# Slot and page one-hots of a two-layer mixture-of-experts kernel, compared choice by choice against a scalar per partition, with the token numbers multiplied into the slots' one-hots

## The edit

The two compares of a tile, each over all choices at once with both inputs as tensors (one of them a broadcast), become one `tensor_scalar` per choice, whose compared number is a scalar per partition. The slot compare multiplies its result with the tile's token number, a second scalar per partition. So `token_pages`, its buffer and its semaphore go, and TensorE reads the page one-hots themselves. The page one-hots of a choice get an even width (39 becomes 40).

```diff
+        OH_PAGES = tuple(n_ + n_ % 2 for n_ in PAGES)
...
-        oh_tok = carve(OH * 192).bitcast(F16).rearrange("p (s n) -> p s n", s=OH)
...
                     pe.wait_ge(oh_done, NT * f + t + 1)
-                    pe.wait_ge(oh_tok_done, NT * f + t + 1)
                     for j in range(k):
-                        last = pe.matmul(misc[:, 0:n], oh_slot[:, t % OH, j, :], oh_tok[:, t % OH, j * n:(j + 1) * n],
+                        last = pe.matmul(misc[:, 0:n], oh_slot[:, t % OH, j, :], oh_page[:, t % OH, j * wide:j * wide + n],
                                          start=t == 0 and j == 0, stop=t == NT - 1 and j == k - 1)
...
-            def token_pages(ph):
-
-                f, kind = FFN[ph], KIND[ph]
-                w = TOPK[kind] * PAGES[kind]
-                for t in range(NT):
-                    a.wait_ge(oh_done, NT * f + t + 1)
-                    if t >= OH:
-                        a.wait_ge(oh_used, NT * f + t - OH + 1)
-                    a.activation(oh_tok[:, t % OH, 0:w], oh_page[:, t % OH, 0:w], ACT.Copy,
-                                 scale=cst[:, C_TOK + t:C_TOK + t + 1]).then_inc(oh_tok_done, 1)
...
-                    v.tensor_tensor(oh_slot[:, t % OH, 0:k, :],
-                                    half[:, H_SLOT:H_SLOT + P].unsqueeze(1).to_broadcast([P, k, P]),
-                                    slr[:, t, 0:k].unsqueeze(2).to_broadcast([P, k, P]), ALU.is_equal)
-                    v.tensor_tensor(oh_page[:, t % OH, 0:k * n].rearrange("p (k n) -> p k n", k=k),
-                                    half[:, H_PAGE:H_PAGE + n].unsqueeze(1).to_broadcast([P, k, n]),
-                                    pgf[:, t, 0:k].unsqueeze(2).to_broadcast([P, k, n]),
-                                    ALU.is_equal).then_inc(oh_done, 1)
+
+                    for j in range(k):
+                        v.tensor_scalar(oh_slot[:, t % OH, j, :], half[:, H_SLOT:H_SLOT + P], slr[:, t, j:j + 1],
+                                        cst[:, C_TOK + t:C_TOK + t + 1], ALU.is_equal, ALU.mult)
+                    for j in range(k):
+                        ins = v.tensor_scalar(oh_page[:, t % OH, j * wide:(j + 1) * wide], half[:, H_PAGE:H_PAGE + wide],
+                                              pgf[:, t, j:j + 1], None, ALU.is_equal)
+                    ins.then_inc(oh_done, 1)
```

More of the change, by code:

```diff
@@ L281, in build @@
         oh_done = sem("oh_done")
-        oh_tok_done = sem("oh_tok_done")
         oh_used = sem("oh_used")
@@ L522, in slot_map @@
                 f, kind = FFN[ph], KIND[ph]
-                n, k = PAGES[kind], TOPK[kind]
+                n, k, wide = PAGES[kind], TOPK[kind], OH_PAGES[kind]
                 names.clear()
@@ L1054, in _ @@
             split_head(14, HEADW)
-            token_pages(0)
             page_loop(0)
@@ L1081, in _ @@
             route_exp(2, NBLK - 1)
-            token_pages(2)
             page_loop(2)
@@ L1090, in _ @@
                     shared_block(3, b)
-            token_pages(3)
             page_loop(3)
@@ L1110, in _ @@
                     scale_block(4, b + 3)
-            token_pages(5)
             shared_block(5, 0)
@@ L1206, in place @@
                 f, kind = FFN[ph], KIND[ph]
-                e, k, n = EXPERTS[kind], TOPK[kind], PAGES[kind]
+                e, k, n, wide = EXPERTS[kind], TOPK[kind], PAGES[kind], OH_PAGES[kind]
                 far_by = book[:, 3, 0:e]
```

## The program it belongs to

```python
x = x + 0.5 * _L0_ffn_ref(_layernorm(x), ...)   # phase 0: 32 experts, 4 choices per token
x = x + _L0_attn_ref(_layernorm(x), ...)        # phase 1: linear attention
x = x + 0.5 * _L0_ffn_ref(_layernorm(x), ...)   # phase 2: as phase 0
x = x + 0.5 * _L1_ffn_ref(_layernorm(x), ...)   # phase 3: 8 experts, 2 choices, and a shared expert
x = x + _L1_attn_ref(_layernorm(x), ...)        # phase 4: S4D convolution
x = x + 0.5 * _L1_ffn_ref(_layernorm(x), ...)   # phase 5: as phase 3

# inside a routed layer
probs = jax.nn.softmax(x @ router_w.T)
rw, sel = jax.lax.top_k(probs, TOP_K)
...
w_tok = jnp.sum(jnp.where(sel == e, rw, 0.0), axis=-1)
h = jax.nn.silu(x @ gw.T) * (x @ uw.T)
acc = acc + w_tok[:, None] * (h @ dw.T)
```

## Baseline

| what | before |
|---|---|
| median of the runs | 1146.65 us |
| the profiled execution, time and span | 1146.48 us, 1144.7 us |
| busy: PE, DVE, ACT, POOL | 761.2, 665.5, 458.8, 527.2 us |
| slot one-hots (L1232), 32 with 512 and 32 with 256 elements | 684 and 419 ns each |
| page one-hots (L1235), 32 with 384 and 32 with 78 elements | 552 and 233 ns each |
| token numbers into the pages (L910), four and two choices | 615 and 360 ns each |
| a VectorE multiply of two f32 tensors, 128x128 (L1217) | 293 ns |
| stretch 69.50 to 88.50 us: DVE, ACT, PE, POOL busy | 17.73, 9.84, 7.66, 0.00 us |
| stretch 731.00 to 740.50 us: DVE, ACT, PE, POOL busy | 8.57, 5.75, 3.35, 0.00 us |

### Profiler output for the unedited kernel

One profiled execution on the slowest core, in us unless ns is written; L12 is line 12 of the kernel. 1 busy time (PEld: TensorE's weight loads), 2 busy tenths in 40 slices (PEclk: granted clock), 3 DMA queues, 4 the chain that ended last, 5 costly groups with the idle time before them and its releaser, 6 DMA issues.

```text
span 1144.7 us, 19001 instructions
## 1 busy us (share of the span) xinstructions
PE 761.2 (66%) x5716; PEld 543.7 (47%) x5716; DVE 665.5 (58%) x1926; ACT 458.8 (40%) x1034; POOL 527.2 (46%) x622
## 2 busy tenths in 40 slices
PE   4437999542778863899961354299976453899746
PEld 3425777430445541777751132266634442566423
DVE  3595888343666447688733556566545536466444
ACT  4445765221444413676530232355522323355311
POOL 2736777327661001777714764164436301443171
PEclk9999999875888975899986687599996575999979
DMA  6515987923230000786873432044212200343241
GB/s 199 163 59 162 304 273 184 128 97 101 79 92 28 19 19 15 226 263 200 177 113 100 117 96 74 26 140 124 81 57 74 65 19 21 85 115 113 70 140 59
DMA packets 78014, 128.14 MB, mean 112 GB/s; under 512 B 11552, under 2 KB 55008, under 8 KB 77920
## 3 DMA queue, kind: packets, MB, share of 16 engines
q0 software_dynamic: 22176, 60.58, 22.4%
q1 hardware_dynamic: 55744, 66.34, 17.5%
HBM read 81.00 MB, written 45.88 MB: 111 GB/s over the span
## 4 chain that ended last, share of the span: by engine, by line
PE 43%; DVE 22%; DMA 12%; issue 8%; ACT 7%; POOL 7%; DVEq 0%; SPq 0%; ACTq 0%; POOLq 0%
DMA ytab_dram<-work 7%; POOL ring L1703 6%; PE h_ps L606 3%; PE gu_ps L594 3%; PE gu_ps L596 3%; PE gu_ps L595 3%; PE xt_ps L453 3%; DMA ring<-rows_dram,x_idx 3%; PE xt_ps L560 3%; PE y_ps L625 3%; DVE work L1232 3%; PE y_ps L627 2%; PE y_ps L626 2%; ACT xn L873 2%; PE gu_ps L427 2%
## 5 line engine op out<-in xcount | busy, mean ns | idle before, releaser
L1703 POOL DMA_INDIRECT ring<-rows_dram,x_idx x270 | 265.9, 985 | 238.3 <-DVE x_idx L1241 105.5
L1703 POOL DMA_INDIRECT ring<-ytab_dram,y_idx x192 | 186.4, 971 | 171.2 <-issue 78.5
L453 PE MATMUL xt_ps<-ident,xn 128*128 128x128 f32 x192 | 44.2, 374 | 155.4 <-ACT xn L873 101.0
L1295 DVE TENSOR_TENSOR work<-xt_ps,work 128x512 f16<-128x512 f32 (+1 forms) x174 | 99.0, 569 | 43.1 <-ACT work L933 42.6
L1355 DVE SCALAR_TENSOR_TENSOR x<-ring,wk,x 128x256 f32<-128x256 f32 x192 | 84.2, 481 | 57.4 <-DMA ring<-ytab_dram,y_idx 57.4
L560 PE MATMUL xt_ps<-ident,ring 128*128 128x128 f32 x540 | 98.5, 289 | 26.9 <-DMA ring<-rows_dram,x_idx 25.3
L1313 DVE TENSOR_TENSOR work<-h_ps,work 96x256 f16<-96x256 f32 (+1 forms) x174 | 72.7, 418 | 67.7 <-ACT work L951 66.6
L453 PEld LDWEIGHTS xt_ps<-ident,xn 128*128 128x128 f32 x192 | 29.7, 190 | 165.9 <-ACT xn L873 91.9
L933 ACT ACTIVATE work<-xt_ps 128x512 f16<-128x512 f32 (+1 forms) x174 | 87.2, 502 | 51.2 <-PE xt_ps L560 44.5
L1696 POOL TENSOR_TENSOR rstd<-ve,mhalf 128x4 f32<-128x4 f32 x24 | 27.2, 1134 | 166.7 <-DVE ve L1139 166.6
L594 PE MATMUL gu_ps<-w_hi,work 128*128 (+1 forms) x384 | 97.9, 255 | 0.0
(11 more groups left out here) (278 smaller groups left out, 1958.7 us busy)
## 6 DMA issues: line engine op xcount, KB each, us to landing
ytab_dram<-work SPq DMA_DIRECT2D x96, 256.0 KB
work<-w_dram SPq DMA_DIRECT2D x32, 320.0 KB, 4.0
ytab_dram<-work SPq DMA_DIRECT2D x78, 128.0 KB
rows_dram<-xn SPq DMA_DIRECT2D x16, 512.0 KB, 3.2
work<-late_dram SPq DMA_DIRECT2D x16, 304.0 KB, 4.5
ring<-rows_dram,x_idx POOLq DMA_INDIRECT x270, 3.9
ring<-ytab_dram,y_idx POOLq DMA_INDIRECT x192, 2.8
x<-x_dram SPq DMA_DIRECT2D x4, 512.0 KB, 6.5
```

What stands on the lines that cost most here:

```text
L453: last = pe.transpose(xt_ps[0][:, o:o + P], xn[:, i % 2, 2 * h + t, hc * P:(hc + 1) * P], ident[:, :])
L1295: v.tensor_tensor(xu_lo_t[:, u % 2, 0:n * HID], xt_ps[u % 2][:, 0:n * HID], xu_hi_t[:, u % 2, 0:n * HID], ALU.subtract).then_inc(xu_lo, 1)
L1703: pool.indirect_dma_start(ring[:, n % RING, :], None, table, bass.IndirectOffsetOnAxis(idx, 0)).then_inc(landed[n % RING], 16)
```

## On the chip

The kernel now needs 1.7% more time.

The kernel after takes 1166.82 us (median of 4 runs, 1162.97 to 1177.04) beside 1148.29 us for the kernel before: a ratio of 1.0173, 95% interval 1.0137 to 1.0209. It is 18.5 us slower.

The account below looks back on a forecast made before the run. The prediction took VectorE to set the pace in the slot maps. Narrow compares add 10 to 19.5 us, ScalarE's link takes off 2.0 us, so 8 to 17.5 us are added: 1157 us, range 1145 to 1172.

Parts of the forecast that it names:

- this stretch moves the end one for one: Slot maps: each map's end releases GpSimd's gathers, so VectorE's gain or loss there moves the kernel's end equally.
- a floor of 0.13 us: Narrow compares: 0.13 us start to start, paid 8 times per four-choice tile, 1.04 us, nearly all of the 1.07 replaced.
- The way to a faster kernel that was priced at 1131 us: Narrow compares cost only 0.07 us plus a quarter ns per element; about 15 us go; faster by over 1%: 0.13.
- fp16 streams at half or at a quarter ns per element: Narrow compares' streaming, on top of the floor: 19.5 us more at half a ns, 10 us more at a quarter.
- the second scalar, which "may add more": Slot compare: the token number as another per-partition scalar may add time; no size given.
- the upper sum of 17.5 us: All slot maps: upper end of the 8 to 17.5 us added, with fp16 at half a ns per element.
- ScalarE's link: Behind each map's last tile: ScalarE's 0.62 us (0.37 with two choices) leaves the chain, 2.0 us less in all.

## Looking back

### Why the prediction was right in its direction and too small in its size

**The main cause.** In each routed layer VectorE makes the one-hots for a slot map, and the end of the map releases GpSimd's gathers. VectorE sets the pace there, and it got slower. In place of two wide instructions per tile of 128 tokens it issues eight narrow ones (four with two choices), and each pays about 70 ns for itself and about 60 ns more for every scalar per partition. A block of four 128-wide fp16 compares took 0.41 us against an immediate, 0.65 us with one scalar per partition and 0.89 us with two. So a tile with four choices went from 1.07 to 1.51 us and one with two from 0.49 to 0.72 us. Over 16 tiles and four layers, with the ScalarE step that fell away, the slot maps (from the first one-hot to the copy into `x_idx`) grew from 18.5 to 24.8 us twice and from 8.7 to 12.0 us twice. That is 19.3 us, beside 18.5 us measured on the whole kernel (1166.82 against 1148.29 us, ratio 1.0173). Of the 19.3 us the page compares alone cost 8.9 us, and the slot compares with the token numbers in them 10.4 us (ScalarE's saved step already taken off), each measured in a kernel with that half alone.

**That this stretch moves the end one for one: right.** GpSimd's waits for the maps grew by 19.9 us in total, and the other stretches changed by 2.9 us together. In the four kernels with a part of the change the maps grew by 8.9 to 10.4 us and the whole kernel by 8.7 to 12.2 us.

**That a tensor_scalar with a per-partition scalar has a floor of 0.13 us: right.** It was read from one instruction of 8 elements between two others, whose scalar lay in PSUM. With scalars in SBUF the 40-wide page compare took 0.14 us and the 96-wide one 0.155 us. With the page compare alone made choice by choice, the kernel took 1162.83 us, a ratio of 1.0097: the loss appears with one scalar and with ScalarE's step left in. The way to a faster kernel that was priced at 1131 us needed compares of 0.07 us plus a quarter ns per element. An immediate gives just that, 0.102 us for 128 elements, but here the compared number differs from partition to partition.

**That fp16 streams at half or at a quarter ns per element: the quarter.** 128 and 32 elements against an immediate took 0.102 and 0.078 us, about a quarter ns per element. The Trainium skill, page "VectorE: DVE Perf Modes", section "The perf-mode tier table", gives tensor_scalar on 16-bit data in SBUF the fourfold rate; the trace agrees, with this quarter ns against 1 ns for the compare of two tensors. That compare took 0.60 us for 512 elements and 0.34 us for 256. A fourfold rate saves much less than the eight fixed costs take.

**The step that failed: the second scalar, which "may add more" and had no term in the sum.** At a quarter ns per element the sum gave 10 us, less 2 us for ScalarE: 8 us, with one scalar in every compare. The second scalar adds 60 ns to each slot compare, 192 in all: 0.06 x 192 = 11.5 us. 8 + 11.5 = 19.5 us, beside the 19.3 us by which the maps grew. The forecast of 1157 us stood 10.4 us above the 1146.65 us then known, where 18.5 us were measured. That the range (1145 to 1172 us) still held the 1166.82 us is in part luck: the upper sum of 17.5 us came from half a ns per element, a rate that the runs refute, and it happened to stand in for most of the missing term. With the second scalar left out (both compares choice by choice, ScalarE's step kept) the slot compare fell from 0.222 to 0.162 us and the kernel took 1160.26 us, ratio 1.0101. With a multiply by an immediate in it, it stayed at 0.162 us (1163.75 us, ratio 1.0115), so the cost is the scalar's and not the second operation's. The trace of the kernel before had the price already (groups of VectorE by form, mean ns behind the comma):

```profile
L1190 DVE TENSOR_SCALAR book<-book 128x8 f32<-128x8 f32 x2 | 0.3, 171 | 0.1
L1198 DVE TENSOR_SCALAR book<-book,cst 128x8 f32<-128x8 f32 x2 | 0.5, 231 | 0.1
L1394 DVE SCALAR_TENSOR_TENSOR late_hi<-late_hi 128x256 f32<-128x256 f32 x16 | 6.5, 422 | 13.6 <-ACT late_hi L1001 13.6
L1355 DVE SCALAR_TENSOR_TENSOR x<-ring,wk,x 128x256 f32<-128x256 f32 x192 | 84.2, 481 | 57.4 <-DMA ring<-ytab_dram,y_idx 57.4
```

The first and third take an immediate, the second and fourth a scalar per partition (`cst`, `wk`): 60 and 59 ns more, though the operations differ otherwise (add against compare, minimum against multiply). A second scalar could have been given the same as an estimate.

**That ScalarE's link falls away for 2.0 us: about right, and too little.** The multiply by the token numbers ran on ScalarE beside VectorE's next tile and was on the chain only once per map, 0.62 or 0.37 us. Moving it into VectorE's slot compares put 11.5 us on the chain. With the pages put back to one wide compare, the slots' half alone took 1162.56 us, ratio 1.0107, though ScalarE's step was gone.

### What to carry to other kernels

Price an instruction on VectorE as a fixed part, a part per scalar per partition and a part per element, here 70 ns, 60 ns and a quarter ns (tensor_scalar, fp16) or 1 ns (the compare of two tensors) per element. At 128 elements the one-input form with one scalar took 0.162 us, and its share of the wide compare 0.60 / 4 = 0.15 us, so narrow forms lose here already with one scalar. By these prices, with one scalar and four choices, they would win from about 150 elements per choice on (an estimate; 0.13 us + 0.25 ns per element against 0.02 us + 1 ns; no run has such a width). Work that a second engine does hidden beside the pacing one is not saved by folding it in as a "free" second operand: here the operand cost 60 ns in each of 192 instructions.

### What the runs showed of the hardware that was not expected

Each scalar per partition costs VectorE the same 60 ns, the second as the first: 0.102, 0.162 and 0.222 us for 128 fp16 elements with none, one and two. The multiply behind the compare costs nothing (0.65 us for four slot compares with and without it). The fixed part without scalars, 0.102 us less 128 quarter ns, is 70 ns, close to that of the compare of two tensors (0.15 us for 78 elements at about 1 ns each leave 0.07 us). The Trainium skill, page "Vector Engine (DVE) Microarchitecture Reference", paragraph "Rate slope and fixed cost", gives about 75 ns per instruction, and the trace agrees within 5 ns.
